# A memset that waits for itself behind each indirect transfer of a routed two-FFN kernel

### Which function is being tuned?

```python
def reference(x, ...):
    x = x + 0.5 * ffn(layernorm(x), scale, centroids, up_w, down_w)
    x = x + attn(layernorm(x), W_rkv, b_rkv, W_o, b_o, nu_log, gamma_log)
    x = x + 0.5 * ffn(layernorm(x), scale, centroids, up_w, down_w)
    return x

def ffn(x, scale, centroids, up_w, down_w):
    xn = rms_norm(x, scale)
    ids = argmin(dist2(xn, centroids), axis=-1)
    for e in range(8):
        a, g = split(xn @ up_w[e], 2)
        out = where(ids == e, (a * silu(g)) @ down_w[e], out)
    return out + x

def attn(x, ...):
    r, k, v = split(x @ W_rkv + b_rkv, 3)
    k = exp(k); kv = k * v
    u1, u2 = scan(lam, kv), scan(lam, k)          # along the sequence
    return (u1 + gamma * kv) / (u2 + gamma * k + 1e-6) * sigmoid(r) @ W_o + b_o
```

### What was edited?

Behind each of the 142 indirect transfers POOL clears a buffer of 128 x 64 fp32 elements that nothing reads, and waits on a semaphore for that memset to finish before it goes on to its next instruction. `step.mark` lets the memset add one to a counter, and `step.after` waits for the counter's value.

```diff
+        pause_row = sb("pause_row", [P, P // 2])
...
+            def pause():
+
+                step.after(step.mark(pool.memset(pause_row[:, :], 0.0)))
+
             def gather_x(j):
                 pool.indirect_dma_start(gathered[:, j % GATHER_BUFS, :], None, xn_dram,
                                         bass.IndirectOffsetOnAxis(ap=src_tok[:, j:j + 1], axis=0)
                                         ).then_inc(tile_gathered[j % GATHER_BUFS], 16)
+                pause()
...
                 for t in range(BT * b, BT * (b + 1)):
                     pool.indirect_dma_start(slot_dram, bass.IndirectOffsetOnAxis(ap=pos2[:, t:t + 1], axis=0),
                                             rows_out[:, t, :], None).then_inc(scattered[g], 16)
+                    pause()
...
             def gather_y(t):
                 pool.indirect_dma_start(xn[:, t, :], None, y_dram,
                                         bass.IndirectOffsetOnAxis(ap=pos_i[:, t:t + 1], axis=0)
                                         ).then_inc(y_gathered[t // BT], 16)
+                pause()
...
                 pool.indirect_dma_start(out_rows, bass.IndirectOffsetOnAxis(ap=token, axis=0),
                                         out_buf(j), None, bounds_check=TOKENS - 1,
                                         oob_is_err=False).then_inc(out_stored, 16)
+                pause()
```

### Where does the old version spend its time?

How to read it: one execution, slowest core, us unless ns; L and a number is a source line. 1 busy time by engine, 2 the same in 40 slices (tenths; PEclk the granted TensorE clock), 3 DMA queues, 4 the chain that set the end, 5 groups by cost and what they waited for, 6 DMA issues and landing times.

```text
span 321.5 us, 5649 instructions
## 1 busy us (share of the span) xinstructions
PE 234.3 (73%) x1269; PEld 183.2 (57%) x1269; DVE 239.4 (74%) x753; ACT 185.5 (58%) x490; POOL 199.6 (62%) x211
## 2 busy tenths in 40 slices
PE   3992289999999628453848556494637889999991
PEld 3992156999999503121534323354435379999991
DVE  4976853666666526999999999899998766666661
ACT  2479205988887404461553826446214768888880
POOL 7440037777660077878669545767977677676676
PEclk9999999999999957959677695876555699999998
DMA  6996001343242212110010000101013354441100
GB/s 185 268 316 190 0 17 50 84 99 101 78 88 60 73 46 53 35 33 24 9 34 8 27 0 1 37 1 37 11 38 101 103 148 133 134 136 41 49 26 11
DMA packets 27879, 23.19 MB, mean 72 GB/s; under 512 B 4538, under 2 KB 24137, under 8 KB 27848
## 3 DMA queue, kind: packets, MB, share of 16 engines
q1 hardware_dynamic: 23304, 13.71, 15.0%
q0 software_dynamic: 4544, 9.12, 10.2%
HBM read 13.04 MB, written 10.23 MB: 72 GB/s over the span
## 4 chain that ended last, share of the span: by engine, by line
PE 37%; DVE 32%; issue 13%; POOL 9%; ACT 5%; DMA 3%; POOLq 0%; ACTq 0%; DVEq 0%
PE y_ps L1330 7%; POOL out L496 5%; DVE down_raw L1199 5%; PE up_ps L1303 4%; PE up_ps L1304 4%; PE up_ps L1305 4%; PE ht_ps L1319 4%; DVE rows_stats L764 3%; POOL x_xn L488 3%; PE tr L1234 2%; PE tr L1294 2%; PE up_ps L1248 2%; PE up_ps L1385 2%; PE y_ps L1248 2%; DVE x_xn L1183 2%
## 5 line engine op out<-in xcount | busy, mean ns | idle before, releaser
L472 POOL DMA_INDIRECT gathered<-xn_scratch,src_tok x39 | 37.0, 949 | 36.4 <-DVE src_tok L985 22.8
L1003 DVE TENSOR_TENSOR hid<-up_ps,silu 128x256 f32<-128x256 f32 x78 | 33.1, 424 | 33.2 <-ACT silu L618 32.4
L1330 PEld LDWEIGHTS y_ps<-down_half,ht 128*128 128x128 f32 x312 | 46.1, 190 | 7.5 <-issue 1.4
L488 POOL DMA_INDIRECT x_xn<-y_scratch,pos_i x32 | 32.9, 1027 | 25.7 <-DMA y_scratch<-y_out 16.9
L1330 PE MATMUL y_ps<-down_half,ht 128*128 x312 | 47.8, 276 | 0.2
L496 POOL DMA_INDIRECT out<-rows_mem,x_xn x36 | 35.4, 983 | 15.6 <-issue 13.3
L610 ACT ACTIVATE xt_hi<-tr,cols 128x128 fp32r<-128x128 f32 x78 | 28.6, 367 | 21.1 <-PE tr L1294 20.7
L601 ACT ACTIVATE rows_log<-rows_arg 128x12 f32<-128x12 f32 x12 | 2.6, 213 | 65.8 <-DVE rows_arg L794 65.8
L1303 PE MATMUL up_ps<-up_hi,xt_hi 128*128 x78 | 38.2, 490 | 2.6 <-DVE xt_lo L994 2.6
L483 POOL DMA_INDIRECT slot_scratch<-rows_mem,pos x32 | 32.7, 1021 | 10.5 <-issue 8.8
L994 DVE SCALAR_TENSOR_TENSOR xt_lo<-tr,cols,xt_hi 128x128 fp32r<-128x128 f32 x78 | 27.2, 349 | 13.6 <-ACT xt_hi L610 6.3
(11 more groups left out here) (223 smaller groups left out, 604.8 us busy)
## 6 DMA issues: line engine op xcount, KB each, us to landing
x_xn<-slot_scratch SPq DMA_DIRECT2D x39, 72.0 KB, 1.9
y_scratch<-y_out SPq DMA_DIRECT2D x13, 192.0 KB
x_xn<-in_L_attn_inputs SPq DMA_DIRECT2D x8, 256.0 KB, 4.8
up_raw<-in_L_ffn_up_w SPq DMA_DIRECT2D x1, 2048.0 KB, 9.4
xn_scratch<-x_xn SPq DMA_DIRECT2D x8, 256.0 KB, 3.6
slot_scratch<-empty_row SPq DMA_DIRECT2D x9, 72.0 KB, 3.0
gathered<-xn_scratch,src_tok POOLq DMA_INDIRECT x39, 2.5
out<-rows_mem,x_xn POOLq DMA_INDIRECT x36, 2.3
```

What stands on the lines that cost most here:

```text
L472: pool.indirect_dma_start(gathered[:, j % GATHER_BUFS, :], None, xn_dram, bass.IndirectOffsetOnAxis(ap=src_tok[:, j:j + 1], axis=0)).then_ ...
L488: pool.indirect_dma_start(xn[:, t, :], None, y_dram, bass.IndirectOffsetOnAxis(ap=pos_i[:, t:t + 1], axis=0)).then_inc(y_gathered[t // BT] ...
L1003: v.tensor_tensor(hid[:, n % HID_BUFS, :], up_ps[n % 2][:, 0:HID], silu[:, n % 2, :], ALU.mult).then_inc(hid_ready, 1)
L1330: last = mm(y_ps[n % 2][:, 0:D], ht[:, n % HT_BUFS, c * P:(c + 1) * P], down_half[:, at], start=c == 0, stop=c == 1)
```

### How fast was the old version?

| | before |
|---|---|
| time, median of three runs | 323.18 us |
| profiled execution, its own time | 323.94 us |
| its span | 321.5 us |
| busy PE / DVE / ACT / POOL | 73% / 74% / 58% / 62% |
| mean granted TensorE clock | 0.863 of 2.4 GHz |
| L472 gathers into the first experts, x39 | 37.0 us busy, 949 ns each |
| L488 gathers of the results, x32 | 32.9 us busy, 1027 ns each |
| L483 scatters by slot, x32 | 32.7 us busy, 1021 ns each |
| L496 scatters to the output, x39 | 35.4 + 2.9 us busy, 983 ns each |

### Faster or slower?

The kernel now needs 8.6% more time.

The changed kernel takes 350.48 us (median, 349.7 to 351.84) against 322.89 us for the kernel before, run beside it: 27.6 us more, a ratio of 1.0858 (95% interval 1.0835 to 1.0882). The forecast was slower, but 330.5 us, with 338 us as the upper end of its range.

The account below looks back on a forecast made before the run. Bounds taken: 1.47 us tiles in the expert stages, successive gathers between the first one and attention. Terms: 323.2 + 0.3 + 2.2 + 1.0 + 4 = 330.7 us; predicted 330.5 us, range 325 to 338 us.

Parts of the forecast that it names:

- The first expert stage loses about 0.3 us: First expert stage: gathers at about 1.45 us stay just within the tile's 1.47 us, adding 0.3 us.
- Eleven pauses on the path ahead of attention add 2.2 us: Between first expert stage and attention: gathers follow each other with nothing else able to run, so 11 x 0.2 = 2.2 us.
- The pauses around and inside attention add 1 us: Four gathers behind those ahead of attention delay POOL's first denominator, +0.5 us; four pauses per batch inside attention, +0.5 us.
- A pause costs 0.2 us wherever it stands: All transfers: 0.15 + 0.2 - 0.15 = 0.2 us per pause; output scatters at 1.49 us miss 1.47 us tiles, tail +4 us.
- the wait, put at 0.2 us: Each pause: a POOL instruction waiting for an earlier one starts 0.2 us after it.
- The memset, put at 0.15 us: Each pause: clearing 64 elements takes about 0.15 us, between 101 ns for 8 and 205 ns for 128.
- The eight scatters by slot right ahead: Right ahead of the output scatters: eight scatters add 1.6 us to the output's start at 265.32 us.
- The way to no slowdown: Between two transfers: memset and wait vanish in POOL's 0.30 us idle, cycle stays 1.25 us, time 323.2 us; no-change chance 0.09.

### Why the prediction had the direction right and the size wrong

**The main cause.** The 39 pauses behind the scatters to the output cost most of the 27.6 us, because in front of each of these scatters stands a register move (the bound 4095 of its bounds check) and the wait for the memset sits on that move. A transfer that itself waits for the memset started 0.27 to 0.28 us after its end; one behind a register move that waits started 0.79 us after it. That made the cycle, from one scatter's start to the next, 0.98 + 0.17 + 0.79 = 1.94 us, where a tile takes 1.47 us, so POOL fell behind the whole stage and went on for 29 us after TensorE had ended. With the bound put into a register once, and every memset, wait and bounds check kept, the gap was 0.28 us and the time 329.94 us instead of 350.48 us. With these 39 pauses left out and the other 103 kept it was 326.15 us. With a bounds check, and so a register move, put on the first 39 gathers as well, their gap went from 0.27 to 0.77 us and the time to 370.3 us.

The steps of the prediction in turn:

- *The first expert stage loses about 0.3 us, since the gathers stay within a tile's 1.47 us.* The gathers took 1.38 us each and the stage lost nothing: the first gather behind it started at 112.37 us, 112.55 us before.
- *Eleven pauses on the path ahead of attention add 2.2 us.* The twelve gathers took 128.27 - 112.37 = 15.90 us from first to last, 13.74 us before: +2.2 us. That this agrees is partly luck. Two of the gathers, the sixth and the tenth, took 1.26 and 1.28 us instead of 0.95 us, which is 0.6 us of it, and no run shows why; the eleven pauses themselves cost 1.5 us.
- *The pauses around and inside attention add 1 us.* The twelfth gather started 128.27 - 126.29 = 2.0 us later and the second expert stage began 2.6 us later, against the forecast's 3.5 us. So these pauses cost 0.6 us; between 129 and 258 us POOL was idle for 29 us.
- *A pause costs 0.2 us wherever it stands, so that the output scatters take 1.49 us and the tail adds 4 us.* This is the step that failed. A pause cost 0.13 to 0.14 us behind a gather (1.38 to 1.39 against 1.25 us) and 0.65 us behind an output scatter (1.94 against 1.29 us). The term that was mis-sized is the wait, put at 0.2 us: the transfer started 0.27 us after the memset behind a gather and 0.79 us after it behind an output scatter. The memset, put at 0.15 us, took 0.17 us, and the whole idle time of 0.30 us was saved, not 0.15 us. That POOL would no longer keep up with tiles of 1.47 us was right, but it fell 0.47 us behind with every tile and not 0.02 us. The eight scatters by slot right ahead took 1.0 us longer, where 1.6 us had been put down. The span grew by 26.5 us, of which 2.6 us came before TensorE's end; the tail added 23.9 us.
- *The way to no slowdown: memset and wait vanish in the 0.30 us of idle time between two transfers.* Half of it is so. With the memset kept behind the output scatters but not waited for, the gap was 0.16 us and the cycle 1.30 us. It is the wait that does not vanish.

**What the profile before could have told.** One rate was taken for all four kinds of transfer, from an early POOL instruction that waited 0.2 us for its predecessor. The output scatters had shown their own rate. In the steady part of the last stage they waited for a tile's result, and in the kernel before the result of one was ready at 299.73 + 0.28 = 300.01 us and its scatter started at 300.87 us, 0.86 us later. DVE's timeline, POOL's timeline and the chain of waits of the kernel before (POOLq, L496 is the register move):

```profile
299.73 0.28 DVE L1011 TENSOR_TENSOR rows_mem<-y_ps,rows_mem 128x128 f32<-128x128 f32 x1
```

```profile
300.87 0.98 POOL L496 DMA_INDIRECT out<-rows_mem,x_xn  x1 [0.49 <-issue]
```

```profile
300.11 0.03 POOLq L496
300.14 0.73 issue
300.87 0.67 POOL out L496
```

The 0.73 us that the chain calls "issue" is what a late wait cost ahead of these scatters. Here the late wait, for the row, sat on an instruction of the sequencer just ahead of the register move; in the changed kernel the wait for the memset sat on the move, and from the move's end to the scatter's start it was 329.84 - 329.11 = 0.73 us again. The pause gave each scatter a wait that is always late, for it ends just before the scatter could start. A gather that waited for a transpose in the kernel before had started 0.27 us after it (83.22 + 0.27 = 83.49 us to 83.76 us), on TensorE's and POOL's timelines:

```profile
83.22 0.27 PE L1294 MATMUL tr<-ident,gathered 128*128 128x128 f32 x1
83.76 0.94 POOL L472 DMA_INDIRECT gathered<-xn_scratch,src_tok  x1 [0.54 <-PE tr L1294]
```

The Trainium skill bears on this: Perfetto Trace Analysis, section Per-engine timelines, says that an instruction for POOL is pushed into a wait queue where it waits for its semaphores, while the sequencer goes on to the next one; an instruction that the sequencer carries out itself keeps it until its semaphores are there. These traces agree in the register move, which started 0.02 us after the memset's end and had been held until then, and in the gap: 0.27 us where the transfer waits, 0.77 to 0.81 us where the register move does. How far the sequencer goes on while a transfer waits they do not settle: with the bound in a register its next record came 0.04 us after the memset's end.

The half microsecond can pass ahead of time. With the 39 pauses behind the output scatters left out, the sequencer's waits for four rows that were already there stand at 269.89, 270.51, 271.13 and 271.74 us, 0.61 to 0.62 us apart, while the scatters started 1.29 us apart. So the sequencer spent about 0.6 us on a scatter, register move included, and did it while earlier transfers ran. What it does in this time has no record in the traces; that it reads and prepares the transfer is argued, not shown. Whether a late wait of the sequencer costs as much without a register move stays open, as it happened in no run.

### What carries over to other kernels?

A wait has the price of the instruction that it lands on: look in the compiled program at which instruction carries the wait and what stands between it and the work, and at the time from a releaser's end to the start in the trace, for each kind of instruction and not for one of them. Constants that an instruction takes from a register belong in a register ahead of the loop; here a bound written as a number cost 0.5 us per output scatter as soon as the wait for the engine's own memset sat on its register move. And a queue that has just enough room (1.29 us of work in a 1.47 us tile) should be costed by what happens once it is over the limit, since the excess is then paid by every tile.

### What did the runs show of the hardware?

- An indirect transfer on POOL started 0.27 to 0.28 us after the memset that it waited for, and 0.77 to 0.81 us after it when the wait sat on a register move ahead of the transfer; a register move whose wait was long over left a gap of 0.16 us.
- The sequencer spent 0.61 to 0.62 us on an output scatter with its register move, and did so ahead of time when no wait held it.
- A memset of 128 x 64 elements between two transfers, not waited for, left the cycle nearly as it was, at 1.30 us instead of 1.29 us.
- The gathers were busy for 1.01 us instead of 0.95 us each once they had a bounds check and its register move.
